# Causal attention's inputs brought in during the feed-forward layer, whose jobs are reordered

## The diff under test

The buffers and semaphores of causal attention's weights, rotary tables, mask, keys and low query parts are now made ahead of the feed-forward layer. That layer issues the loads, sets the constant halves of the low queries and of the first key buffer on GpSimd, and casts the mask on ScalarE. Its streams are reordered: VectorE normalises the rows block by block and, in the hidden jobs, ends the shifts of one job before it takes the peaks of the next, with the sum into x ahead of both; ScalarE sizes a block ahead of each of the first two Silus; TensorE turns the fourth block of rows one step later. Behind the last job VectorE takes the statistics and moments of x, which the next norm uses as they are.

```diff
-def layer_norm(nc, ctx, x, xnT, identity, name):
-
-
+def layer_norm(nc, ctx, x, xnT, identity, name, moments=None):
+
+
+    taken = moments is None
     xn = ctx.enter_context(nc.sbuf_tensor(f"{name}_xn", [P, TILES, E], F32))
-    stats = ctx.enter_context(nc.sbuf_tensor(f"{name}_stats", [P, TILES, 6], F32))
-    moments = ctx.enter_context(nc.sbuf_tensor(f"{name}_moments", [P, TILES, 2], F32))
+    if taken:
...
+            dve.memset(eps[:, :], LN_EPS).then_inc(have_eps, 1)
+            if taken:
+                for t in range(TILES):
+                    dve.bn_stats(stats[:, t, :], x[:, t, :]).then_inc(have_stats, 1)
+                for t in range(TILES):
+                    dve.wait_ge(have_stats, t + 1)
+                    dve.bn_aggr(moments[:, t, :], stats[:, t, :]).then_inc(have_moments, 1)
...
-            act.wait_ge(have_moments, TILES)
+            act.wait_ge(have_eps, 1)
+            if taken:
+                act.wait_ge(have_moments, TILES)
...
+        sp.dma_start(mask_rows[:, :], masks_in).then_inc(loaded_masks, 16)
+        for p in range(2):
+            sp.dma_start(given.head_w[:, p, :], pairs_in[p]).then_inc(given.loaded_w[p], 16)
+            sp.dma_start(given.head_o[:, p, :], pairs_out[p]).then_inc(given.loaded_o[p], 16)
+        for b in range(BLOCKS):
+            cols = slice(b * QB, (b + 1) * QB)
+            sp.dma_start(given.rotary[:, :, cols], rotary_in[:, :, cols]).then_inc(given.loaded_r[b], 16)
...
+        def norm_rows(b):
+            for t in range(4 * b, 4 * b + 4):
+                dve.tensor_scalar(xn[:, t, :], x[:, t, :], moments[:, t, 0:1], rstd[:, t:t + 1],
+                                  ALU.subtract, ALU.mult).then_inc(have_rows, 1)
+
+        def take_stats(j):
+            dve.wait_ge(added, j + 1)
+            for t in range(2 * j, 2 * j + 2):
+                dve.bn_stats(stats[:, t, :], x[:, t, :]).then_inc(have_stats, 1)
+
+        def take_moments(j):
+            for t in range(2 * j, 2 * j + 2):
+                dve.wait_ge(have_stats, t + 1)
+                dve.bn_aggr(moments[:, t, :], stats[:, t, :]).then_inc(have_moments, 1)
+
         dve.memset(eps[:, :], LN_EPS).then_inc(have_eps, 1)
         dve.wait_ge(have_std, 1)
         dve.reciprocal(rstd[:, :], std[:, :]).then_inc(have_rstd, 1)
         dve.wait_ge(have_rstd, 1)
-        for t in range(TILES):
-            dve.tensor_scalar(xn[:, t, :], x[:, t, :], moments[:, t, 0:1], rstd[:, t:t + 1],
-                              ALU.subtract, ALU.mult).then_inc(have_rows, 1)
         for n in range(JOBS + 1):
-            if BLOCKS <= n < JOBS:
+            if n < BLOCKS:
+                norm_rows(n)
+                find_peaks(n)
+                if n:
+                    make_offset(n - 1)
+                floor(n)
+                if n:
+                    shift(n - 1)
+                invert(n)
+                if n:
+                    shift_back(n - 1)
+                normalise(n)
+                continue
+            if BLOCKS < n < JOBS:
                 multiply(n - BLOCKS)
+            if BLOCKS + 3 <= n < JOBS:
+                add(n - BLOCKS - 3)
+            make_offset(n - 1)
+            shift(n - 1)
+            shift_back(n - 1)
+            if n == BLOCKS:
+                multiply(0)
             if n < JOBS:
                 find_peaks(n)
-            if n >= 1:
-                make_offset(n - 1)
-            if n < JOBS:
                 floor(n)
-            if n >= 1:
-                shift(n - 1)
-            if n < JOBS:
                 invert(n)
-            if n >= 1:
-                shift_back(n - 1)
-            if BLOCKS + 3 <= n < JOBS:
-                add(n - BLOCKS - 3)
-            if n < JOBS:
                 normalise(n)
+        for j in range(PAIRS - 3):
+            take_stats(j)
+        for j in range(PAIRS - 4):
+            take_moments(j)
         for j in range(PAIRS - 3, PAIRS):
             add(j)
+            take_moments(j - 1)
+            take_stats(j)
+        take_moments(PAIRS - 1)
 
     @block.gpsimd
     def _(pool):
+        pool.memset(given.q_low[DH:P, :, 0, :].bitcast(F32), 0.0).then_inc(given.q_filled, 1)
+        pool.memset(given.q_low[0:DH, :, 1, :].bitcast(F32), 0.0).then_inc(given.q_filled, 1)
+        pool.wait_ge(given.q_filled, 2)
+        pool.memset(given.k_both[DH:P, 0, 0, 1, :].bitcast(F32), 1.0).then_inc(given.k_filled, 1)
+        pool.memset(given.k_both[0:DH, 0, 1, 1, :].bitcast(F32), 1.0).then_inc(given.k_filled, 1)
+        pool.wait_ge(given.k_filled, 2)
         for n in range(JOBS):
...
+        def copy_rows(c):
+            k = WEIGHT_TURNS + c
+            copy_turned(k, x_t[:, c * QB:(c + 1) * QB], turned[:, k % 2, :])
+
         size(0)
-        for c in range(BLOCKS):
-            k = WEIGHT_TURNS + c
-            if c + 1 < BLOCKS:
-                size(c + 1)
-            copy_turned(k, x_t[:, c * QB:(c + 1) * QB], turned[:, k % 2, :])
-            if c < 2:
-                swish(c)
+        size(1)
+        copy_rows(0)
+        size(2)
+        swish(0)
+        size(3)
+        copy_rows(1)
+        swish(1)
+        copy_rows(2)
+        act.wait_ge(loaded_masks, 16)
+        act.activation(given.beyond[:, :], mask_rows[:, :], ACT.Copy).then_inc(given.cast, 1)
         size(BLOCKS)
+        copy_rows(3)
         for i in range(PAIRS):
...
         project_gate(0)
         project_up(0)
+        project_gate(1)
         turn_rows(1)
-        project_gate(1)
         turn_rows(2)
-        turn_rows(3)
         for i in range(PAIRS + 2):
+            if i == 1:
+                turn_rows(3)
...
-        def load_rotary(b):
-            cols = slice(b * QB, (b + 1) * QB)
-            sp.dma_start(rotary[:, :, cols], rotary_in[:, :, cols]).then_inc(loaded_r[b], 16)
-
-        load_w(0)
-        load_rotary(0)
-        sp.dma_start(outputs[:, 1, 0:4 * P], masks_in).then_inc(loaded_masks, 16)
-        for b in range(1, BLOCKS):
-            load_rotary(b)
-        load_w(1)
-        load_o(0)
-        load_o(1)
...
-        act.wait_ge(loaded_masks, 16)
-        act.activation(beyond[:, :], outputs[:, 1, 0:4 * P], ACT.Copy).then_inc(cast, 1)
...
-        pool.memset(q_low[DH:P, :, 0, :].bitcast(F32), 0.0).then_inc(q_filled, 1)
-        pool.memset(q_low[0:DH, :, 1, :].bitcast(F32), 0.0).then_inc(q_filled, 1)
-        pool.wait_ge(q_filled, 2)
-        for p in range(2):
-            if p:
-                pool.wait_ge(k_filled, 2)
-            pool.memset(k_both[DH:P, p, 0, 1, :].bitcast(F32), 1.0).then_inc(k_filled, 1)
-            pool.memset(k_both[0:DH, p, 1, 1, :].bitcast(F32), 1.0).then_inc(k_filled, 1)
+        pool.wait_ge(k_filled, 2)
+        pool.memset(k_both[DH:P, 1, 0, 1, :].bitcast(F32), 1.0).then_inc(k_filled, 1)
+        pool.memset(k_both[0:DH, 1, 1, 1, :].bitcast(F32), 1.0).then_inc(k_filled, 1)
...
-        with ExitStack() as stage:
-            fp4_feed_forward(nc, stage, x, fp4_store, identity, moments)
-        with ExitStack() as stage:
-            layer_norm(nc, stage, x, xnT, identity, "ln2")
-        with ExitStack() as stage:
-            causal_attention(nc, stage, x, xnT, causal_in, causal_out, rotary_in, masks_in, minus_identity,
-                             bias_rows[:, 1, :])
+        with ExitStack() as prepared:
+            given = causal_inputs(nc, prepared)
+            with ExitStack() as stage:
+                fp4_feed_forward(nc, stage, x, fp4_store, identity, moments, given, causal_in, causal_out, rotary_in,
+                                 masks_in)
+            with ExitStack() as stage:
+                layer_norm(nc, stage, x, xnT, identity, "ln2", moments)
+            with ExitStack() as stage:
+                causal_attention(nc, stage, x, xnT, given, causal_in, causal_out, minus_identity, bias_rows[:, 1, :])
```

More of the change, by code:

```diff
@@ L8 @@
 from contextlib import ExitStack
+from dataclasses import dataclass
 F32 = mybir.dt.float32
@@ L40 @@
 CW = 6 * P + 4
+SLOTS = 4
 LOG_EXP_SET = "natural_log_exp_and_others"
 SQRT_SET = "sqrt_and_others"
-def layer_norm(nc, ctx, x, xnT, identity, name):
+def layer_norm(nc, ctx, x, xnT, identity, name, moments=None):
+    taken = moments is None
     xn = ctx.enter_context(nc.sbuf_tensor(f"{name}_xn", [P, TILES, E], F32))
-    stats = ctx.enter_context(nc.sbuf_tensor(f"{name}_stats", [P, TILES, 6], F32))
-    moments = ctx.enter_context(nc.sbuf_tensor(f"{name}_moments", [P, TILES, 2], F32))
+    if taken:
+        stats = ctx.enter_context(nc.sbuf_tensor(f"{name}_stats", [P, TILES, 6], F32))
+        moments = ctx.enter_context(nc.sbuf_tensor(f"{name}_moments", [P, TILES, 2], F32))
     std = ctx.enter_context(nc.sbuf_tensor(f"{name}_std", [P, TILES], F32))
@@ L55, in layer_norm @@
         flipped = ctx.enter_context(nc.psum_tensor(f"{name}_flipped", [P, 2, QB], F32))
+    have_eps = ctx.enter_context(nc.semaphore(f"{name}_have_eps"))
     have_stats = ctx.enter_context(nc.semaphore(f"{name}_have_stats"))
@@ L65, in _ @@
```

(77 more changed lines are left out.)

## The program it belongs to

```python
x = x + distance_attention(layernorm(x))        # layer 0

# feed-forward of layer 0: everything is quantised to FP4, in blocks of 16 along the last dim
def fp4_quant_dequant(x):
    xb = x.reshape(x.shape[:-1] + (x.shape[-1] // 16, 16))
    scale = jnp.maximum(jnp.max(jnp.abs(xb), axis=-1, keepdims=True) / 6.0, 1e-12)
    idx = jnp.searchsorted(_MID, jnp.abs(xb / scale))
    return (_GRID[idx] * jnp.sign(xb / scale) * scale).reshape(x.shape)

def fp4_linear(x, w):
    return jnp.einsum('bsk,nk->bsn', fp4_quant_dequant(x), fp4_quant_dequant(w))

n = layernorm(x)
h = jax.nn.silu(fp4_linear(n, w_gate)) * fp4_linear(n, w_up)     # 128 -> 352
x = x + fp4_linear(h, w_down)                                    # 352 -> 128

# causal attention of layer 1: 16 heads of 64, rotary embedding of q and k
n = layernorm(x)
q, k, v = (heads(n @ w.T + b) for w, b in ((wq, bq), (wk, bk), (wv, bv)))
q, k = rope(q), rope(k)
attn = softmax(where(causal, -inf, q @ k.T) / sqrt(64))
x = x + merge(attn @ v) @ wo.T + bo
x = x + fourier_layer(layernorm(x))
```

## The kernel as it stood

| | before |
|---|---|
| time, median of 3 | 2718.05 us (2712.32 to 2721.19) |
| the profiled execution | 2718.41 us, span 2716.7 us |
| TensorE busy | 2432.6 us (90%) |
| VectorE, ScalarE, GpSimd busy | 68%, 70%, 67% |
| feed-forward, first to last instruction | 1531.92 to 1613.31 us |
| norm, first to last instruction | 1613.60 to 1623.92 us |
| causal attention, first load issued | 1624.17 us |
| its first score | 1655.75 us |

### Profiler output for the unedited kernel

The page is one execution under the profiler, slowest core; times in us unless marked ns, Lnnn a source line. Parts: engine busy times, 40 slices in busy tenths (PEclk is TensorE's granted clock), DMA queues, the critical chain, the costliest instruction groups (busy, mean ns, idle before and its releaser), DMA issues. The chain is left out here.

```text
span 2716.7 us, 28342 instructions
## 1 busy us (share of the span) xinstructions
PE 2432.6 (90%) x9604; PEld 1161.5 (43%) x9604; DVE 1840.7 (68%) x2816; ACT 1892.3 (70%) x1259; POOL 1823.3 (67%) x933
## 2 busy tenths in 40 slices
PE   5899989999999898989897675889999999999997
PEld 3443434343434343433333252445555555555453
DVE  7777777777777777777587673666666666666552
ACT  4799999999999999999999531233433343434342
POOL 1487777777777777787888422356767576666674
PEclk8999999999999999999999786899999999999997
DMA  4221131221211312212110003322121222122200
GB/s 102 51 76 48 42 83 38 52 72 38 75 48 42 83 36 54 72 38 67 28 32 9 8 20 76 71 64 60 42 66 47 66 53 56 46 59 48 55 16 21
DMA packets 87170, 139.91 MB, mean 52 GB/s; under 512 B 15106, under 2 KB 22658, under 8 KB 87026
## 3 DMA queue, kind: packets, MB, share of 16 engines
q1 hardware_dynamic: 87026, 138.09, 20.6%
HBM read 34.60 MB, written 24.07 MB: 22 GB/s over the span
## 5 line engine op out<-in xcount | busy, mean ns | idle before, releaser
L655 POOL TENSOR_TENSOR da_sums<-da_sums,da_weights 128x1024 f32<-128x1024 f32 x442 | 1060.0, 2398 | 172.6 <-ACT da_weights L613 136.6
L757 DVE TENSOR_SCALAR da_weights<-da_scores 128x1024 f32<-128x1024 f32 x512 | 623.7, 1219 | 216.0 <-PE da_scores L544 213.7
L1733 ACT ACTIVATE ca_weights<-ca_scores 128x512 f32<-128x512 f32 (+3 forms) x640 | 307.4, 532 | 581.0 <-PE ca_scores L1691 569.4
L1847 POOL TENSOR_TENSOR ca_sums<-ca_sums,ca_weights 128x1024 f32<-128x1024 f32 (+3 forms) x264 | 521.1, 1974 | 110.9 <-ACT ca_weights L1733 94.2
L559 PE MATMUL da_mixed<-da_weights,da_values 128*64 128x512 f32 x2048 | 559.6, 628 | 3.8 <-ACT da_weights L613 3.7
L543 PE MATMUL da_scores<-da_q_high,da_k_both 128*128 128x512 f32 x1024 | 514.2, 502 | 12.5 <-DVE da_weights L757 6.6
L611 ACT ACTIVATE da_weights<-da_weights,da_eps 128x4096 f32<-128x4096 f32 (+2 forms) x99 | 465.6, 4703 | 0.4
L613 ACT ACTIVATE da_weights<-da_weights 128x4096 f32<-128x4096 f32 (+2 forms) x99 | 457.8, 4624 | 9.4 <-ACT da_weights L611 0.4
L604 ACT ACTIVATE da_weights<-da_weights 128x4096 f32<-128x4096 f32 (+1 forms) x97 | 450.6, 4705 | 16.1 <-DVE da_weights L757 15.7
L544 PE MATMUL da_scores<-da_q_low,da_k_both 128*128 128x512 f32 x1024 | 415.0, 405 | 0.0
L543 PEld LDWEIGHTS da_scores<-da_q_high,da_k_both 128*128 128x128 f32 x1024 | 199.1, 194 | 328.1 <-issue 250.0
(11 more groups left out here) (189 smaller groups left out, 2553.1 us busy)
## 6 DMA issues: line engine op xcount, KB each, us to landing
ca_k_both<-ca_top SPq DMA_DIRECT2D x128, 128.0 KB, 2.4
ca_q_high<-ca_top SPq DMA_DIRECT2D x128, 128.0 KB, 2.4
da_q_high<-da_top SPq DMA_DIRECT2D x124, 128.0 KB
k_store<-da_top SPq DMA_DIRECT2D x112, 128.0 KB
da_k_both<-k_store SPq DMA_DIRECT2D x28, 512.0 KB
ca_k_both<-ca_rest SPq DMA_DIRECT2D x64, 128.0 KB, 2.4
ca_q_low<-ca_rest SPq DMA_DIRECT2D x64, 128.0 KB, 2.4
da_q_low<-da_rest SPq DMA_DIRECT2D x62, 128.0 KB
```

What stands on the lines that cost most here:

```text
L655: pool.tensor_tensor(total, total, weights[:, u % RING, :], ALU.add).then_inc(summed, 1)
L757: dve.tensor_scalar(weights[:, g % RING, :], scores[:, g % 2, :], -2.0, 0.0, ALU.mult, ALU.max).then_inc(clipped, 1)
L1733: act.activation(weights[:, g % RING, h, c0:QB], scores[:, k % BANKS, c0:QB], ACT.Exp, scale=SCALE).then_inc(weighed, 1)
L1847: pool.tensor_tensor(total, total, new, ALU.add).then_inc(summed, 1)
```

## Timing with the edit

About level: a run takes 0.27% less time than it did.

The changed kernel took 2713.49 us (median of 10 runs, 2707.83 to 2714.35) against 2719.82 us for the kernel before beside it (10 runs, 2712.32 to 2727.1): a ratio of 0.9973, 95% interval 0.9962 to 0.9984. It is 6.3 us faster, where 15 were forecast, and 2713.49 us lies above the forecast range.

A forecast was written before the change was run, and what follows sets the result against it. Where the change acts, no engine was taken to be full for long: a chain of starts and hand-overs between two attentions. 3.7 + 2.7 - 0.9 + 3.0 + 3.0 + 3.7 = 15.2 us gained, so 2703 us, between 2696 and 2710.

The forecast's parts named there:

- Norm, 3.0 us: Norm behind the feed-forward layer: ScalarE waited 3.08 us for the moments; they are ready now, so 3.0 us goes.
- Attention's start, 3.0 + 3.7 us: Attention's start: 3.0 us of TensorE's 4.18 us wait for weights goes, and 3.7 us of the keys' 8.05 us move.
- The wait of the second hidden job, 3.7 us: Feed-forward, VectorE: the second job's product waited 4.31 us for its up projection; about 3.7 us of this should go.
- The order of the hidden jobs, 0.55 us in each of five: Feed-forward, VectorE: GpSimd beside reductions and small steps gives 1.1 us a job, dependent steps lose 0.5; 2.7 us in all.
- The fills "cost nothing": Feed-forward layer: GpSimd's fills move into the layer's first wait and cost nothing.
- The tail, 0.9 us: End of the feed-forward layer: the statistics of the last tiles add 0.9 us behind the last sum.
- The way to a slower end, a lower clock in the attention that follows: Following attention, 1000 us: granted clock 0.96 instead of 0.98 would add 20 us, ending at 2723 us; chance of slower 0.03.

## Review

### Why the prediction was right in part and wrong in its sum

The main cause of the measured outcome: the gains behind the feed-forward layer came in full, 3.0 us in the norm and 6.9 us at the start of attention, but the feed-forward layer, forecast 5.5 us shorter, became 4.1 us longer. The largest single part of that is VectorE's new order inside the hidden jobs: with that order alone put back as it was, the last scaling ended 2.3 us earlier. (The stage then took 82.0 us instead of 85.8; the other 1.5 us lie behind the last scaling, where TensorE's clock was higher.) The forecast had the new order giving 2.7 us.

- **Norm, 3.0 us.** Right: the stage went from 10.6 to 7.6 us, for the moments were ready.
- **Attention's start, 3.0 + 3.7 us.** Right: 6.9 us, the loads gone from ahead of the projections (wait of 0.94 us instead of 4.18) and from beside the keys' move (4.37 us instead of 8.05).
- **The wait of the second hidden job, 3.7 us.** Right in kind: it went from 4.31 us to nothing. With the hidden order put back and GpSimd's fills (memsets of attention's buffers, which the change had moved into this layer) put back too, the last scaling ended 67.6 us after the stage's start, 3.3 us ahead of a kernel that had all streams in the old order as well (70.9 us). A part of the gain was lost again to norms taken block by block: those of the third and the fourth block, now beside GpSimd's products, took 1.85 us each instead of 1.11. What that cost the stage no run shows.
- **The order of the hidden jobs, 0.55 us in each of five.** Wrong, and this is the step that failed most: that GpSimd would then work beside reductions and small steps was taken to be free. The scaling did fall from 1.97 to 0.89 us, 1.1 us as said. But the first small step behind the peaks, 0.17 us by itself, took 0.68 because it waited for GpSimd's product to end: 0.5 us in each job that the forecast put at nothing. Dependent steps standing back to back cost the rest, about 0.6 us where 0.5 were estimated. Jobs with a sum into x took 6.22 us instead of 6.25. In the jobs without one there had been nothing to win: the old order started the scaling just ahead of GpSimd, GpSimd took the delay (1.96 us against 1.38), and such a job took 4.8 us; the new order took 6.04. Two such jobs at 1.2 us each make up the 2.3 us, and the forecast had left them out.
- **The fills "cost nothing".** Wrong. GpSimd was free, but VectorE was not: four row norms took 3.76 us beside the fills, and 1.12 us with the fills alone moved back to attention; the last scaling then ended 2.3 us earlier. Nor did moving the fills gain anything: attention reached its first score in 24.7 us with them at its start and without.
- **The tail, 0.9 us.** The moments' part was right: 0.75 us between the last sum and the end. The clock was left out. The three last down projections ran at 1.2 GHz and took 3.78 us each, against one of three before. With nine spare products (their results are read by nobody) that kept TensorE busy there, they took 2.05 us, the tail fell from 14.1 to 10.4 us, and attention's start by another 1.9. Of the tail's growth of 2.9 us against the kernel before, the 2.1 us that the moments leave are put down to this by subtraction. Whether the lower clock belongs to the change is open: two or three of the last three down projections ran at 1.2 GHz in all six kernels that keep the change or part of it without spare products, one did in the kernel before, and each kernel was profiled once. A kernel with all streams in the old order and no fills had the same slow tail (14.3 us), so the new order is not needed for it.
- **The last norm** was not in the forecast at all: 1.3 us lost. The change set a second wait ahead of the square root, and its table load of 1.28 us then came behind the moments. With the one wait back the stage took 10.6 us again.
- **The way to a slower end, a lower clock in the attention that follows**, did not happen: 0.97 in the changed kernel and in the kernel before, over all that follows the first score.

Forecast and measured, then: 5.5 us shorter became 4.1 longer (9.6 us). Taken one at a time, 5.0 of that is the hidden order (from -2.7 to +2.3), 2.3 the fills, 2.0 the tail and 0.4 a smaller gain from the wait; with hidden order and fills put back together the last scaling ended 4.1 us earlier and not 4.6, so these shares are good to about 0.5 us. Another 1.3 us went in the last norm. The stretches behind, 2.1 us shorter in this one profile, are scatter: over seven kernels with the same attention its body took 1032.5 to 1035.3 us.

What blocked what can be read in the rows. Row norms and the divisor, which have one tensor input, were held up by fills and by products on GpSimd alike; the scaling, with two inputs, took 1.97 us beside a product instead of 0.89, and no run has it beside a fill; the peaks and the statistics, with one input too, never slowed (0.69 us beside a fill, 0.88 beside a product; 0.20 for each of ten statistics). The Trainium skill, in "SBUF — State Buffer", section "Who interferes with whom", says that VectorE and GpSimd share one pair of ports, that whoever comes first holds it for a whole instruction, that instructions with two SBUF inputs collide only with reads by GpSimd, that `tensor_scalar`, the operation of the row norms and the divisor, can enter a mode that uses the shared pair, and that reductions never collide. This trace agrees where it can show it: 1.97 us for the scaling where GpSimd was first, 1.96 for GpSimd where the scaling was first, 0.68 for the divisor behind a product; that two inputs do not collide with a fill, no run here shows.

### What to carry to other kernels

Before work is moved onto an idle GpSimd, look at what VectorE does in those microseconds, not only at whether GpSimd is free: here row norms and a small step of 0.17 us were held up until GpSimd's instruction had ended, while reductions were not. An order that spares one collision must be priced job by job, with the jobs that had no collision counted too. In the last jobs of a stage look at TensorE's granted clock as well as its work; a few spare products in its gaps may pay, as they did here with 3.8 us.

### What the runs showed of the hardware that was not expected

Memsets on GpSimd of 64x2048 slowed VectorE's row norms from 0.28 us each (1.12 for four) to 0.94 (3.76), though they read nothing. TensorE's granted clock was 0.50 (1.2 GHz) over the feed-forward layer's last 18.6 us, when down projections came behind pauses of 1.17 to 2.17 us, and 1.00 in the tail when spare products had cut the pauses to 0.6 us or less. A second wait added ahead of the square root moved its table load of 1.28 us from ahead of the moments' arrival to behind it.
